# A fused two-layer block on eight cores: layer 1's square sums moved from GpSimd to TensorE, its output matmuls on three PSUM banks

**Profiler page.** The page is one execution under the profiler, slowest core; times in us unless marked ns, Lnnn a source line. Parts: engine busy times, 40 slices in busy tenths (PEclk is TensorE's granted clock), DMA queues, the critical chain, the costliest instruction groups (busy, mean ns, idle before and its releaser), DMA issues.

```text
span 5924.4 us, 82099 instructions; the slowest of 8 cores (5883.1 to 5924.4 us)
## 1 busy us (share of the span) xinstructions
PE 5559.9 (94%) x25537; PEld 2506.0 (42%) x25537; DVE 3051.4 (52%) x4760; ACT 1147.0 (19%) x1823; POOL 575.9 (10%) x706
## 2 busy tenths in 40 slices
PE   5989999989999999998999999998899999999975
PEld 1434444434444444443444444444344444444432
DVE  5656555556566366664656366563543521431135
ACT  3202020203031030302121021211232312220022
POOL 0000000000000000000000000001212211220032
PEclk8999999999999999999999999998899999999987
DMA  6898969698989768699777777686435454445432
GB/s 144 169 217 178 216 132 211 130 226 207 205 206 231 240 183 226 184 230 181 219 185 213 239 188 220 176 254 222 141 127 193 139 192 149 142 145 183 152 110 67
DMA packets 312704, 1091.94 MB, mean 184 GB/s; under 512 B 31216, under 2 KB 54672, under 8 KB 282320
## 3 DMA queue, kind: packets, MB, share of 16 engines
q1 hardware_dynamic: 137648, 460.48, 24.2%
q0 software_dynamic: 63904, 238.49, 23.4%
q10 hardware_dynamic: 110736, 387.72, 21.0%
HBM read 1072.81 MB, written 272.57 MB: 227 GB/s over the span
## 4 chain that ended last, share of the span: by engine, by line
PE 84%; DMA 8%; DVE 4%; issue 2%; ACT 1%; POOL 1%; ACTq 0%; DVEq 0%; POOLq 0%
PE ps L610 37%; PE ps L651 16%; PE ps L727 7%; PE ps L703 7%; PE ps L709 7%; DMA BIG<-xs 3%; DMA BIG<-res_in 2%; PE ps L851 2%; DMA BIG<-xb 2%; PE ps L668 2%; PE ps L681 2%; DMA xs<-BIG 1%; PE ps L912 1%; PE ps L559 1%; PE ps L563 1%
## 5 line engine op out<-in xcount | busy, mean ns | idle before, releaser
L610 PE MATMUL ps<-BIG 128*128 128x512 bf16 x10752 | 2352.3, 381 | 25.9 <-DVE BIG L1482 22.4
L610 PEld LDWEIGHTS ps<-BIG 128*128 128x128 bf16 x10752 | 1054.1, 98 | 1310.5 <-issue 53.9
L651 PE MATMUL ps<-BIG 128*128 128x512 bf16 x5376 | 1188.4, 382 | 66.9 <-DVE BIG L1642 33.8
L651 PEld LDWEIGHTS ps<-BIG 128*128 128x128 bf16 x5376 | 520.4, 98 | 733.0 <-issue 133.2
L1528 DVE TENSOR_TENSOR BIG<-ps,BIG 128x512 f32<-128x512 f32 x576 | 393.1, 689 | 743.9 <-PE ps L610 383.8
L1037 ACT ACTIVATE BIG<-ps 128x512 f32<-128x512 f32 x576 | 342.9, 596 | 2039.4 <-PE ps L610 1841.1
L1642 DVE SCALAR_TENSOR_TENSOR BIG<-ps,BIG 128x512 f32<-128x512 f32 x672 | 464.5, 691 | 491.4 <-PE ps L651 436.3
L703 PE MATMUL ps<-BIG 128*128 128x512 bf16 x2048 | 480.4, 389 | 11.0 <-ACT BIG L1198 11.0
L709 PE MATMUL ps<-BIG 128*128 128x512 bf16 x2048 | 462.9, 379 | 0.0
L727 PE MATMUL ps<-BIG 128*128 128x512 bf16 x2048 | 451.9, 382 | 0.0
L1714 DVE TENSOR_TENSOR BIG<-BIG,ps 128x512 bf16<-128x512 f32 x128 | 87.7, 686 | 688.8 <-PE ps L709 649.3
(11 more groups left out here) (193 smaller groups left out, 3475.9 us busy)
## 6 DMA issues: line engine op xcount, KB each, us to landing
BIG<-wgu_b SPq DMA_DIRECT2D x448, 512.0 KB, 6.3
xs<-BIG ACTq DMA_DIRECT2D x112, 1024.0 KB, 10.4
BIG<-xs ACTq DMA_DIRECT2D x104, 1024.0 KB, 13.0
BIG<-wgu POOLq DMA_DIRECT2D x192, 512.0 KB, 8.7
BIG<-wdn_b SPq DMA_DIRECT2D x190, 512.0 KB, 6.8
wgu_b<-BIG SPq DMA_DIRECT2D x128, 512.0 KB, 7.4
BIG<-xs ACTq DMA_DIRECT2D x128, 512.0 KB, 8.2
BIG<-wdn POOLq DMA_DIRECT2D x121, 512.0 KB, 13.1
```

The source lines that it names most:

```text
L610: mm = t.matmul(ps[:], w[:, k * 128:(k + 1) * 128], self.bf(form, k), start=(begins and k == 0), stop=(k == 7), skip_group_check=True)
L651: mm = t.matmul(ps[:], w[:, k * 128:(k + 1) * 128], self.hf(form, k), start=(begins and k == 0), stop=(k == 7), skip_group_check=True)
```

**Timings so far.**

| quantity | value |
|---|---|
| time, median of 3 runs | 5944.71 us (5941.25 to 6003.66) |
| profiled execution: time; span of its slowest core | 5925.51 us; 5924.4 us |
| busy over the span: PE, DVE, ACT, POOL | 94%, 52%, 19%, 10% |
| first matmul of the plain passes (L703); last matmul of them (L727) | 4025.9 us; 5726.6 us |
| window 4025 to 4300 us (275 us): PE busy, by stretches | 24.0 of 35, 53.0 of 65, 55.0 of 75, 86.0 of 100 us |
| window 5100 to 5600 us: PE busy; granted clock | 499.2 of 500 us; 1.00 |
| window 5735 to 5924 us: PE busy, by stretches | 22.2 of 65, 44.8 of 60, 31.3 of 65 us |
| granted TensorE clock in those three stretches | 0.55, 0.82, 0.66 |

**Computes.**

```python
# layer 0
x = x + 0.5 * ffn(layernorm(x), w_gate_up, w_down)   # silu(gate) * up, inner size 8192
x = x + tanh(layernorm(x) @ B.T) @ C.T + D * layernorm(x)
x = x + 0.5 * ffn(layernorm(x), w_gate_up, w_down)
# layer 1
x = x + 0.5 * sel(layernorm(x))
x = x + ssm(layernorm(x))     # two projections, conv of 4, scan over tokens, projection out
x = x + 0.5 * sel(layernorm(x))

def sel(x):                   # 8 experts, each of rank 8
    d = (x - mean_diff[n]) / norm(x - mean_diff[n])
    gate = sigmoid(slope[n] * (((select_weight[n] @ d) ** 2).sum() - center[n]))
    s, i = gate.max(n), gate.argmax(n)
    return (1 - s) * x + s * (bias_w[i] + lora_degen[i] @ (lora_update[i].T @ (x - debias_w[i])))
```

**Modification.**

- GpSimd's arithmetic in layer 1 goes: the squares are written in bf16 and summed over slices by matmuls with one column of ones into one row of bank 6, which ScalarE copies out; the multiplies by `FB` that GpSimd had are VectorE's.
- Bank 6 holds that row while `f` and `a` write their outputs, so those use banks 4, 5, 7 instead of 4 to 7.
- The mean of `a` is worked out from the mean before `f`, the gate products and the column sums of the low-rank weights (`GROW`), which `con` makes; VectorE's sum of slices goes.
- For the layer norm before the first `f`, VectorE makes the bf16 copy.
- `con`'s constants are loaded ahead of `x`; tasks have one to three steps more, and the first pass two steps in every fourth slot instead of every second.

```diff
 NADD = 672
 SEL = 32
+OUT = (4, 5, 7)
 CW = 137
 EPS = 1e-5
...
     def plain(self):
         P, Q = 0, 1
-        g2 = Ffn(Unit(Q, 1), lambda sl: 1 + sl % 2 * (sl < 84))
+        g2 = Ffn(Unit(Q, 1), lambda sl: 1 if sl % 4 or sl >= 84 else 2)
         g3 = Ffn(Unit(P, 2), lambda sl: 1)
         self.passes = [g2, g3]
...
         def layer1(u, start, X, XB, ready, free, dps, nxt):
             of = {"X": X, "XB": XB, "u": u}
-            T_.append(Task("sum", start, 16 // dps, L=3 * u, ready=ready, free=free, dps=dps,
+            T_.append(Task("sum", start, 16 // dps + 1, L=3 * u, ready=ready, free=free, dps=dps,
                            **of))
-            T_.append(Task("f", 0, 12, F=2 * u, L=3 * u, **of))
-            T_.append(Task("a", 0, 17, U=u, L=3 * u + 1, **of))
-            T_.append(Task("f", 0, 11, F=2 * u + 1, L=3 * u + 2, **of))
+            T_.append(Task("f", 0, 14, F=2 * u, L=3 * u, **of))
+            T_.append(Task("a", 0, 19, U=u, L=3 * u + 1, **of))
+            T_.append(Task("f", 0, 12, F=2 * u + 1, L=3 * u + 2, **of))
             T_.append(Task("out", 0, 1, F=2 * u + 1, nxt=nxt, **of))
 
-        T_.append(Task("con", 2, 5))
+        T_.append(Task("con", 1, 5))
         layer1(0, 0, P, 0, lambda d: (self.s_xp[0][d // 4], 48), [], 2, 1)
-        layer1(1, 66, P, 0, reload(1), [(self.s_au, 2)], 4, 3)
-        layer1(2, 126 + 5, Q, 1, res(g2), [upd(g2)], 2, None)
-        layer1(3, 138 + 89, P, 2, res(g3), [upd(g3)], 2, None)
+        layer1(1, 70, P, 0, reload(1), [(self.s_au, 2)], 4, 3)
+        layer1(2, 0, Q, 1, res(g2), [upd(g2)], 4, None)
+        layer1(3, 206, P, 2, res(g3), [upd(g3)], 2, None)
         self.tasks = T_
...
     def pe_sum(self, task):
-        for e in range(task.n):
-            if task.p["L"] == 0:
-                self.pe_wcen(e)
+        p = task.p
+        for e in range(-1, task.n - 1):
+            if p["L"] == 0:
+                self.pe_wcen(e + 1)
+            if e >= 0:
+                for d in range(p["dps"] * e, p["dps"] * (e + 1)):
+                    self.pe_square(p["L"], d)
             yield
+
+    def pe_square(self, L, d):
+
+        t = self.t
+        if d == 0:
+            self.bank(6, self.s_row, L + 1)
+        t.wait_ge(self.s_sq, NLP + 16 * L + d + 1)
+        t.matmul(self.ps[6][0:1, :], self.ONES[:, 0:1], self.SQB[d % 4], start=(d == 0),
+                 stop=(d == 15)).then_inc(self.s_sqs, 1)
...
         t = self.t
         b6 = self.bank(6, sem, val)
-        t.wait_ge(self.s_s2, 15 * L + 15)
+        t.wait_ge(self.s_row, L + 1)
         for i in range(4):
-            mm = t.matmul(b6[:, i:i + 1], self.S2[:, i * 128:(i + 1) * 128], self.ONEF[:, 0:1],
-                          start=True, stop=True)
-        if L % 3 == 1:
-            t.wait_ge(self.s_s1, 15 * (L // 3) + 15)
-            for i in range(4):
-                mm = t.matmul(b6[:, 4 + i:5 + i], self.S1[:, i * 128:(i + 1) * 128],
-                              self.ONEF[:, 0:1], start=True, stop=True)
+            mm = t.matmul(b6[:, i:i + 1], self.ROWS[:, i * 128:(i + 1) * 128],
+                          self.ONEF[0:1, 0:1], start=True, stop=True)
         mm.then_inc(self.s_lst, 1)
...
             self.s_cmm, 1)
+        t.wait_ge(self.s_gs, 5)
+        b6 = self.bank(6, self.s_cac, 3)
+        t.matmul(b6[:, 0:73], self.ONEF[0:73, :], self.GDG, start=True, stop=True).then_inc(
+            self.s_cmm, 1)
         yield
...
-        self.pe_stat(L, self.s_sel, SEL * F + 4)
-        yield
         if F == 0:
             self.pe_wcen(11)
+        self.pe_stat(L, self.s_sel, SEL * F + 4)
         yield
         yield
         if F == 0:
             self.pe_wcen(13)
+        yield
+        yield
+        if F == 0:
+            self.pe_wcen(15)
         t.wait_ge(self.s_sel, SEL * F + 29)
         b7 = self.bank(7, self.s_cbs, F + 1)
         t.matmul(b7[:], self.ONEF[:], self.CD, start=True, stop=True).then_inc(self.s_cb, 1)
...
-        if F == 0:
-            self.pe_wcen(15)
         t.wait_ge(self.s_mm, F + 1)
         for e in range(4):
             w = self.w_pe()
             for dd in range(4):
                 d = e * 4 + dd
-                ps = self.bank(4 + d % 4, self.s_fadd, 16 * F + d + 1)
+                ps = self.bank(OUT[d % 3], self.s_fadd, 16 * F + d + 1)
                 t.matmul(ps[:], w[0:73, dd * 128:(dd + 1) * 128], self.MMX[0:73],
                          start=True, stop=True).then_inc(self.s_fo, 1)
+            if F % 2 == 0 and e >= 2:
+                for d in range(4 * e - 8, 4 * e - 4):
+                    self.pe_square(L + 1, d)
             yield
+        if F % 2 == 0:
+            for e in (2, 3):
+                for d in range(4 * e, 4 * e + 4):
+                    self.pe_square(L + 1, d)
+                yield
...
-        self.pe_stat(L, self.s_ar, 5 * U + 3)
-        yield
         proj(0, self.s_xc, 4 * U + 1, self.s_xpj)
         proj(1, self.s_xc, 4 * U + 2, self.s_xpj)
         yield
-        t.wait_ge(self.s_ar, 5 * U + 5)
+        self.pe_stat(L, self.s_ar, 4 * U + 2)
+        yield
+        proj(2, self.s_xc, 4 * U + 3, self.s_xpj)
+        yield
+        t.wait_ge(self.s_ar, 4 * U + 4)
         b7 = self.bank(7, self.s_rbs, U + 1)
         t.matmul(b7[:], self.ONEF[:], self.CD, start=True, stop=True).then_inc(self.s_rb, 1)
         yield
-        proj(2, self.s_xc, 4 * U + 3, self.s_xpj)
         proj(3, self.s_xc, 4 * U + 4, self.s_xpj)
         yield
...
             for dd in range(4):
                 d = 4 * e + dd
                 i = 16 * U + d
-                ps = self.bank(4 + d % 4, self.s_aadd, i + 1)
+                ps = self.bank(OUT[d % 3], self.s_aadd, i + 1)
                 for kc in range(4):
                     if d == 0:
                         t.wait_ge(self.s_rec, 7 * (4 * U + kc) + 7)
                     mm = t.matmul(ps[:], w[:, dd * 512 + kc * 128: dd * 512 + (kc + 1) * 128],
                                   self.YB[:, kc], start=(kc == 0), stop=(kc == 3))
                 mm.then_inc(self.s_ao, 1)
+            if e >= 2:
+                for d in range(4 * e - 8, 4 * e - 4):
+                    self.pe_square(L + 1, d)
+            yield
+        for e in (2, 3):
+            for d in range(4 * e, 4 * e + 4):
+                self.pe_square(L + 1, d)
             yield
...
+        self.act_load32(0)
+        s.dma_start(out=self.TM[:, 0:256], in_=dr["mudb"]).then_inc(self.s_parc, 16)
+        for c in range(2):
+            s.dma_start(out=self.DG32[c].rearrange("p (e c) -> p e c", e=2),
+                        in_=dr["dgnb"][2 * c:2 * c + 2].rearrange("e p c -> p e c")
+                        ).then_inc(self.s_parc, 16)
...
-        s.activation(XB[:, d * TC:(d + 1) * TC], x, AF.Copy).then_inc(self.s_xb, 1)
+        if L % 3:
+            s.activation(XB[:, d * TC:(d + 1) * TC], x, AF.Copy).then_inc(self.s_xb, 1)
         i = 16 * L + d
         if i >= 4:
-            s.wait_ge(self.s_s2, self.squared(i - 4))
-        s.activation(self.SQF[d % 4], x, AF.Square).then_inc(self.s_sq, 1)
+            s.wait_ge(self.s_sqs, i - 3)
+        s.activation(self.SQB[d % 4], x, AF.Square).then_inc(self.s_sq, 1)
...
+    def act_rows(self, L):
+
+        s = self.s
+        s.wait_ge(self.s_sqs, 16 * L + 16)
+        s.activation(self.ROWS, self.ps[6][0:1, :], AF.Copy).then_inc(self.s_row, 1)
...
                                    OP.add).then_inc(self.s_res, 1)
 
     def dve_sum0(self, task):
-        for e in range(task.n):
-            if task.p["L"] == 0:
-                self.dve_wcen(e)
-            yield
+        v, p = self.v, task.p
+        X, XB, L = self.X[p["X"]], self.XB[p["XB"]], p["L"]
+        for sem, val in p["free"]:
+            v.wait_ge(sem, val)
+        for d in range(16):
+            if L == 0 and d % 2 == 0:
+                self.dve_wcen(d // 2)
+            v.wait_ge(*p["ready"](d))
+            v.tensor_copy(XB[:, d * TC:(d + 1) * TC],
+                          X[:, d * TC:(d + 1) * TC]).then_inc(self.s_xb, 1)
+            if d % p["dps"] == p["dps"] - 1:
+                yield
+        if L == 0:
+            self.dve_wcen(8)
+        yield
 
...
+        v.memset(self.WSB[:, :, 136:137], 1.0).then_inc(self.s_gs, 1)
+        v.wait_ge(self.s_parc, 48)
+        for c in range(2):
+            v.tensor_reduce(self.GSUM[:, c:c + 1], self.DG32[c], AX, OP.add).then_inc(self.s_gs, 1)
+        v.wait_ge(self.s_gs, 3)
+        v.tensor_tensor(self.GSUM[:, 2:3], self.GSUM[:, 0:1], self.GSUM[:, 1:2],
+                        OP.add).then_inc(self.s_gs, 1)
+        v.wait_ge(self.s_gs, 4)
+        v.tensor_scalar(self.GDG, self.ID[0:73, 0:73], self.GSUM[:, 2:3], None,
+                        OP.mult).then_inc(self.s_gs, 1)
+        yield
         v.wait_ge(self.s_m16, 1)
         v.wait_ge(self.s_cmm, 1)
...
                         self.AA[:, :, 64:128].rearrange("p i (n h) -> p i n h", n=8),
```

(141 more changed lines are left out.)

45 lines of the change are left out of this document (8 added, 37 removed).

**After the run.** The edit cost 1.1% of the run time.

The changed kernel takes 6010.82 us (median of four executions, three of them 6004.84 to 6011.99), against 5944.71 us before: the ratio is 1.0111, with a 95% interval of 1.0081 to 1.0140. It is slower. The profiled execution took 6011.99 us, the span of its slowest core is 6010.9 us.

The account below looks back on a forecast made before the run. From 4025 us on TensorE was taken to bound the kernel: two feed-forward passes, then a 197 us tail. Terms 35 - 3 + 62 + 5 - 45 - 18 = +36 us gave 5980 us, range 5900 to 6030.

Parts of the forecast that it names:

- The wait for the add: Passes: with three output banks, each step's fourth matmul waits for that step's first add; +78 us against 16.3 before, net +62.
- What would go: Passes: waits for weight centering, `mudb`, Pool and selection shrink or mostly go, with the clock at the start; -45 us together.
- The work on TensorE: Passes: one 512-column matmul per squared slice, about ten layer norms, +35 us; the mean's weight-swapped sums go, -3.
- The clock behind a stall: Passes: extra idle of TensorE lowers the granted clock a little; +5 us.
- The tail: Fourth token unit's exposed layer 1: first update -13 us, projection's wait -9, last update +4; net -18.
- The first update: Tail: 36 us long, becomes 23, with multiplies of 0.69 us instead of 1.35 beside Pool; -13 us.
- the 9 us between the last add and the projection: Tail: the projection no longer waits 10.8 us after the last add for Pool's squares; -9 us.
- The last update: Tail: VectorE does all multiplies; +4 us.
- The strongest other side: Passes: VectorE's adds keep ahead, three banks cost nothing beyond today; sum -26 to -50 us, time about 5905 us.

**Why the prediction was right and wrong.**

The direction was right and so was the mechanism that was put first; the size was not. The forecast was 36 us slower, to 5980 us, with within 1% as the likeliest; the kernel came out 1.11% slower, at 6010.82 us against 5944.71. The time lay in the range. "The passes" below is the stretch of a core from the first gate matmul to the last down matmul of the plain feed-forward passes, and "the tail" is the rest. By these stages, free of when a core gets there, the passes went from 1701.9 to 1787.4 us, where the forecast's terms make +54, and the tail from 197.9 to 188.0, where they make -18: +75.6 us in all, twice the 36. The medians of the slowest core lie only 66 us apart; that is chance, as few executions were taken and cores get to the passes up to 61 us apart.

The main cause of the measured outcome is the order of VectorE's work under three banks. Once bank 6 is held by the sum of squares, the fourth output matmul of each step waits for the first add of that step, and VectorE has four multiplies for the next step ahead of it. TensorE's wait for that add went from 16.3 to 66.9 us on core 5. With the adds put ahead of the multiplies and nothing else changed, the passes took 1717.7 us instead of 1787.4, 69.7 us less. Three banks alone in the old kernel cost 51.1 us. Beside it stands TensorE's added work, the square sums above all: on core 5 its matmuls in the passes, reckoned at full clock, went from 1567.8 to 1609.4 us, 41.6 more. The 69.7 us are not all the change's own cost, as the new order also gave back clock that the old kernel had lost: 43.6 us of TensorE's busy time were lost to a lower granted clock before, 52.8 after, 19.6 with the adds first.

Point by point:

- **The wait for the add.** It was put at 78 us, 62 more than the 16.3 of before. It is 66.9 us, 50.6 more. The wait of a step was put at 4 us; of the 18 long ones, 17 are 3.3 to 3.4 us and one is 5.8. This term was 11 us too high, and so hid part of what the others missed.
- **What would go.** This is the first step that failed, and the largest. 45 us were struck off for waits at the start, for centering, selection and GpSimd, with the clock there. TensorE's idle time in the passes other than for the add was 73.9 us before and still 59.0 after on core 5, 14.9 less. The waits for centering fell from 21.0 to 9.4 us and those for selection from 15.1 to 2.6, that for GpSimd (8.3) went; but the constants loaded first brought a wait of 29.5 us, where there had been one of 7.8, as the table of 73 partitions ran on one DMA engine at 25 GB/s with `x` behind it, and the pass's own down matmuls waited 8.3 us for VectorE's product. With the table split at partition 64 alone, that wait was 8.7 us and the passes took 1767.1 us, 20.3 less. The forecast counted the loads' place in the queue and not how they spread over the engines.
- **The work on TensorE.** The second step: 35 us for the squares less 3 for the sums of the mean, against 41.6 us more at full clock. With 14 of the 16 matmuls of a square sum made one column wide, the passes took 21.8 us less, 0.16 us for each of 135; how much of the rest is the narrow matmuls wasn't measured. The sign and the order are right.
- **The clock behind a stall.** It was put at 5 us for all the extra idle, and 9.2 us more than before were lost to it on core 5. Near as that is, the price of one stall was not in view: behind a stall of 3.3 us the granted clock was 0.62 over 4 us, and sixteen matmuls took 5.16 us instead of 3.45. With the adds first, TensorE's busy time fell by 32.4 us for the same matmuls, beside 38.6 us of wait. With three banks alone in the old kernel 45.2 us of wait came with only 10.4 us of clock, so the price isn't a fixed one.
- **The tail.** Put at -18 us, measured -9.9. The first update was read as 36 us long and forecast at 23; from the copy of the factor `FB` to the last add it took 37.6 us before and 21.5 after. The forecast names the multiply as what got shorter, and that is not where the time went: a multiply took 1347 ns beside GpSimd and 684 without, but there are sixteen instead of eight, 9.9 us against 11.5. VectorE's sum of slices, 16.3 us ahead of the last add, went. The Trainium skill, page "SBUF — State Buffer", section "SBUF: two separate sides", says that VectorE with two SBUF inputs and a GpSimd operation that reads SBUF lock each other out of a shared port pair; the trace agrees in the direction, 1347 ns beside GpSimd and 684 without. The third step that failed was the 9 us between the last add and the projection. It was read as 10.8 us from an add that was not the last; it was 9.6 us before and is 8.5 after. GpSimd's sum went, but ScalarE waited 5.42 us for TensorE to take the first squares, and then finished late. The last update, forecast 4 us longer, took 20.0 us from the copy of `FB` to its last add, against 19.4 before. The rest of the tail, at which the forecast put nothing, got about 7 us longer.
- **The strongest other side**, that the adds keep ahead of the banks and the time falls to 5905 us, 26 to 50 us less, needed the order that putting the adds first made. With that order alone the passes took 15.8 us more than before and the tail 13.3 less, which is 2.5 us more in all. With the table split as well, two cores took 1695.2 and 1695.7 us for the passes and 184.5 for the tail, 20 us less than before; the slowest of four cores took 5907.0 and 5910.3 us, beside 5927.4 of the kernel before. That these times lie near 5905 is chance, as the gain is smaller than the one named, and it took the split table too.

**What to carry to other kernels.**

When a buffer ring loses one place, count per step how many requests go out before the oldest place is freed, and look at what the freeing engine has in program order ahead of the freeing instruction: put the release first and the work for the next step behind it. A wait on a busy TensorE must be priced with the clock that may follow it: here one of 3.3 us cost 5, while three of 18 such waits were followed by no lower clock. When an engine is relieved, count what it gets in exchange: each multiply took half the time, and there were twice as many. And a load placed at the head of a queue must be looked at for how many DMA engines carry it, as all that stands behind it waits: 584 KB over 73 partitions held the queue for 13 us, the same bytes in parts of 64 and 9 for 3.

**What the runs showed of the hardware.**

- The cores reach the same point of the same code up to 61 us apart in one execution, after 4 ms, and which cores are late changes from run to run. A change in one stage of a kernel on eight cores is better read from that stage of every core (within 3 us over the cores before and after the change, within 10 with three banks in the old kernel) than from the slowest core's time.
- A granted clock of 1.00 through a stall of 3.3 us and 0.62 in the 4 us behind it: the price comes after the wait, in busy time, where a table of waits doesn't show it. With the adds put first it was 32 us beside 39 us of wait. With them first, 21 waits of 0.9 to 1.0 us remained, and a lower clock set in at none of them.
- TensorE's busy time times the granted clock was the same for the same program within 1.5 us in 1600, whatever its stalls: 1609.4 us after the change, 1610.5 with the adds first, 1609.2 with the table split. It parts added work from lost clock.
- A DMA over 73 partitions showed a DMA busy share of 0.06 and 25 GB/s; split at 64, 327 GB/s with `x` beside it.
